# The order of two VectorE operations in a state-space mixer: scaling x by dt, and masking the decays

**Profiler page.** How to read it: one execution, slowest core, us unless ns; L and a number is a source line. 1 busy time by engine, 2 the same in 40 slices (tenths; PEclk the granted TensorE clock), 3 DMA queues, 4 the chain that set the end, 5 groups by cost and what they waited for, 6 DMA issues and landing times. The chain is left out here.

```text
span 3572.6 us, 57206 instructions
## 1 busy us (share of the span) xinstructions
PE 3343.3 (94%) x19408; PEld 2724.6 (76%) x19408; DVE 2353.4 (66%) x4228; ACT 2549.3 (71%) x4692; POOL 1749.2 (49%) x1618
## 2 busy tenths in 40 slices
PE   3399999999999999999999999999999999999957
PEld 3278877888788887888788887888778887888834
DVE  8366676666766677666766677666766667666658
ACT  2277777777777777777777777777778777777711
POOL 1154465445644465444644465444654465444534
PEclk7699999999999999999999999999999999999979
DMA  4532243333432344323433344233433344332232
GB/s 146 162 111 85 96 135 126 106 103 107 138 113 99 113 141 136 103 98 113 133 116 108 106 138 139 99 107 106 132 123 109 110 136 130 104 104 83 77 113 74
DMA packets 218392, 408.83 MB, mean 114 GB/s; under 512 B 24704, under 2 KB 86400, under 8 KB 217984
## 3 DMA queue, kind: packets, MB, share of 16 engines
q1 hardware_dynamic: 218112, 405.26, 34.7%
HBM read 353.79 MB, written 51.38 MB: 113 GB/s over the span
## 5 line engine op out<-in xcount | busy, mean ns | idle before, releaser
L665 PE MATMUL pA<-xT,Wc 128*128 128x512 f32 x6912 | 1709.7, 398 | 47.5 <-DMA xT<-scratch_xt 31.5
L665 PEld LDWEIGHTS pA<-xT,Wc 128*128 128x128 f32 x6912 | 1276.6, 189 | 339.0 <-issue 40.1
L724 PE MATMUL pO<-Wo,gT 128*128 128x512 f32 x3072 | 786.3, 405 | 0.0
L922 DVE SCALAR_TENSOR_TENSOR conv<-pA,par,conv 128x511 f32<-128x511 f32 (+2 forms) x960 | 711.5, 747 | 34.4 <-ACT conv L790 5.5
L724 PEld LDWEIGHTS pO<-Wo,gT 128*128 128x128 f32 x3072 | 564.8, 191 | 118.5
L830 ACT ACTIVATE S<-S,tok 128x128 f32<-128x128 f32 x2048 | 627.4, 389 | 8.4
L1045 POOL TENSOR_TENSOR xw<-xdt,tok 128x384 f32<-128x384 f32 x256 | 215.4, 842 | 812.8 <-DVE xdt L969 812.8
L1069 POOL TENSOR_TENSOR gT<-y,gT 128x512 fp32r<-128x512 f32 x256 | 332.4, 1299 | 445.9 <-ACT gT L863 445.9
L808 ACT ACTIVATE hsT<-conv 128x512 f32<-128x512 f32 x256 | 162.0, 633 | 398.3 <-DVE conv L922 398.3
L790 ACT ACTIVATE conv<-pA,par 128x512 f32<-128x512 f32 x320 | 245.4, 767 | 186.0 <-PE pA L665 186.0
L1060 POOL TENSOR_TENSOR y<-y,yi 128x384 f32<-128x384 f32 x256 | 260.8, 1019 | 218.1 <-DVE yi L985 218.1
(11 more groups left out here) (145 smaller groups left out, 3469.4 us busy)
## 6 DMA issues: line engine op xcount, KB each, us to landing
S<-scratch_cum SPq DMA_DIRECT2D x256, 512.0 KB, 3.7
xT<-scratch_xt SPq DMA_DIRECT2D x128, 512.0 KB, 5.3
EC<-scratch_ec SPq DMA_DIRECT2D x512, 96.0 KB, 2.8
raw<-in_wc SPq DMA_DIRECT2D x144, 256.0 KB, 2.7
scratch_acc<-acc SPq DMA_DIRECT2D x128, 256.0 KB, 3.1
acc<-scratch_acc SPq DMA_DIRECT2D x112, 256.0 KB, 3.4
raw<-in_wo SPq DMA_DIRECT2D x64, 256.0 KB, 2.6
scratch_xt<-i_xhl SPq DMA_DIRECT2D x16, 512.0 KB, 3.7
```

The source lines that it names most:

```text
L665: mm = pe.matmul(pA[n % 2][:, :], Wc[:, wl, j, k, :], xT[:, u % 2, xl, k, :], start=(m == 0), stop=(m == 3 * KT - 1))
L724: mm = pe.matmul(pO[c][:, :], gT[:, gl, c * P:(c + 1) * P], Wo[:, wl, p, :], start=(p == 0 and m == 0), stop=(p == XC - 1 and m == 2))
L922: ins = dve.scalar_tensor_tensor(out=conv[:, t % 2, s:], in0=pA[n % 2][:, 0:SEQ - s], scalar=tap_of(kind, q, TAPS - 1 - s), in1=conv[:, t ...
```

**Old kernel.**

| | before |
|---|---|
| median of 3 runs | 3568.98 us (3563.57 to 3569.86) |
| profiled execution: its own time | 3574.47 us |
| its span in the profile | 3572.6 us |
| mean granted TensorE clock, share of full speed | 0.974 |
| TensorE matmul (PE) busy | 3343.3 us (94%) |
| ScalarE (ACT) busy | 2549.3 us (71%) |
| VectorE (DVE) busy | 2353.4 us (66%) |
| GpSimd (POOL) busy | 1749.2 us (49%) |
| L955 scores, 256 of them | 359.6 us, 1405 ns each |
| L969 scaling x, 256 of them | 176.5 us, 689 ns each |
| L922 one tap of a convolution, 960 of them | 711.5 us, 747 ns each |

**Reference program.**

```python
cum = jnp.cumsum(dA.reshape(b, nc, CS, H), axis=2)
Ldec = jnp.exp(cum[:, :, :, None, :] - cum[:, :, None, :, :])
Ldec = jnp.where(mask[None, None, :, :, None], Ldec, 0.0)
scores = jnp.einsum('bcihn,bcjhn->bcijh', Cc, Bc) * Ldec * dtc[:, :, None, :, :]
y_intra = jnp.einsum('bcijh,bcjhp->bcihp', scores, xc)
...
states = jnp.einsum('bcjh,bcjhn,bcjhp->bchpn', dtc * dlast, Bc, xc)
...
y_inter = jnp.einsum('bcihn,bchpn->bcihp', Cc * jnp.exp(cum)[..., None], prev)
y = (y_intra + y_inter).reshape(b, l, H, P) + Dp[None, None, :, None] * x
...
g = y * jax.nn.silu(gate)
...
return g @ out_w.T
```

**Change tried.** In VectorE's instruction stream the scaling of x of pair k+1 stands ahead of the product of the decays and the scores of pair k+1. No operation, operand or wait is added or taken away.

```diff
@@ -1010,8 +1010,8 @@
                     if is_pair(k):
                         advance(k)
                     if is_pair(k + 1):
+                        scale_x(k + 1)
                         scores(k + 1)
-                        scale_x(k + 1)
                     if is_pair(k):
                         skip(k)
                         inherit(k)
```

**Estimate beforehand.** TensorE, busy 94% of the span, was taken to bound the mixer. Gate projection waits 60, plus exposed turn 20, minus earlier scaling of x 9, made about 71 us slower: 3640 us, between 3605 and 3690 us.

**Effect.** New time over old: 1.010, so slower.

The changed kernel takes 3602.29 us (3599.99 to 3603.9), against 3566.28 us of the kernel before on the same chip: 36 us or 1.0% slower, ratio 1.010 with a 95% interval of 1.0083 to 1.0118. Measured again later it took 3601.11 us against 3570.85 us, ratio 1.0091 (1.0074 to 1.0108).

The account below looks back on a forecast made before the run.

Parts of the forecast that it names:

- The main cause: Twice a unit, after the projections of B and C, the gate's projection waits for the later extra convolution: 55 to 75 us.
- the delay of a slot: VectorE's skip, inherit and convolutions start later by 1.22 us less 0.34 us idle, about 0.9 us, in nearly every slot.
- The scores of 2.12 us: Where one scores operation on VectorE takes 2.12 us, skip, inherit and the convolutions start 1.8 us later.
- The exposed turn in slots that prepare weights: VectorE is late there and the turn waits for its states, 29 times: some 0.8 us each, about 20 us.
- The 9.4 us to be had from an earlier scaling of x: Scaling x comes earlier where `across` waited for it, once a unit: 9.4 us back.
- the rival that was named: Pipeline absorbs the later convolutions, only the 9.4 us waits of `across` go: about 3560 us; faster by over 0.2%, chance 0.05.

**Why the prediction was wrong.**

The direction was right and so was the place, but the size was not: 3640 us was predicted, 71 us above the 3568.98 us known then and with 3605 us as the lower bound, and 3602.29 us were measured, 36 us above the 3566.28 us of the kernel before on that chip.

**The main cause** is the one that was forecast. TensorE bounds the mixer. Of the eight slots of a unit, two (p = 5 and 6) follow the projections of B and C, and there TensorE's projection of the gate already waited until VectorE's extra convolution, that of B or C, had read a bank. The scores now stand ahead of that convolution, which starts 0.49 us later, and TensorE waits that much longer: these slots went from 14.45 and 12.56 us to 14.95 and 13.06 us, 30.2 us in 62 slots, while the span grew by 29.4 us. With the old order put back in these slots alone the kernel took 3553.84 us against 3560.27 us of the one before; with the new order in these alone, 3589.12 us.

**The step that failed is the delay of a slot**, put at the 1.22 us of one scores operation less 0.34 us in which VectorE had been idle, "about 0.9 us", up to 1.2 us, and thus 55 to 75 us for 62 slots. It measured 0.49 us, and this term 30 us. Both numbers of the subtraction were off. What an operation adds to a chain is the time from its start to the next one's start, 1.13 us, not its 1.22 us of duration. And the slack was 0.64 us, not 0.34 us: 0.34 us was only the idle time shown ahead of the skip term, while one step further the inherited term had waited for the products across chunks, which ended at 1566.22 us, 0.03 us before it started. When skip came later, that second wait shrank too. With the scores cut to one head, 0.60 us from start to start, the extra convolution started as early as before the change and the loss was gone.

**The scores of 2.12 us** that were to make some slots 1.8 us late did not come. In the new place no scores took over 1.46 us; their mean fell from 1405 to 1220 ns. It is GpSimd's weighing of x, starting just behind them, that grew from 842 to 1755 ns; TensorE has no wait for it.

**The exposed turn in slots that prepare weights** was put at about 20 us, because VectorE would reach the next states later. It was oversized: TensorE's wait for the advanced states went from 43.9 to 48.0 us, and to 51.3 us in another execution of the changed kernel. Nor does it arise from exposing the turn in general, since with the new order everywhere but in the two slots that wait was 39.1 us. What loss there is goes back to the same two slots, in the seven units that prepare weights. With the new order left in these 14 slots and undone in the other 48, the kernel took 3581.63 us against 3570.85 us of the one before, some 17 us more than with all 62 undone, as two ratios taken on two chips have it. That is more than 14 times 0.49 us, and a term that the prediction didn't have is part of it: after a long wait for the states the granted clock fell in some of these units (0.50 behind a wait of 2.87 us), and the matmuls behind it took about twice as long.

**The 9.4 us to be had from an earlier scaling of x** came: the wait of the products across chunks for the scaled x is gone from the trace of the changed kernel. It did not occur once a unit, though: 7.5 of the 9.4 us lay in the seven units that prepare weights, and 17 of the 32 units had none. With all of the change but those two slots, the kernel was 6.4 us faster than before. So the rival that was named, that the pipeline absorbs the later convolutions, holds for three slots in four (194 of 256), and the loss in the others outweighs it.

By the rows of the two traces the sum is 30 + 4 - 9, or 25 us; the span grew by 29.4 and the median by 36 us. The same 19408 matmuls kept TensorE busy for 3343.3 us before and 3348.9 us after: in the first unit the granted clock went from 1.00 to 0.97, and among the seven that prepare weights it stayed at 1.00 in two before and in one after. These 5.6 us would fill the gap to the span, but they change from execution to execution: in another one of the changed kernel the matmuls took 3340.0 us and the span was 3597.0 us. What the median has beyond that isn't settled.

**What to carry to other kernels.**

To find what a moved operation delays, follow its engine from the new place to the first consumer that the bounding engine waits for, and add up every wait on that stretch, not only the next one: each shrinks before the consumer feels anything. Then count only the slots in which that consumer already ends last. A gap ahead of a wait is free room, so fill it with work that nobody waits for soon: here the scores of those two slots belong ahead of the scaling of x or behind the convolutions, and with the scaling first in all other slots the kernel was 0.2% faster than before either way. Where a delay makes TensorE wait for long, look at its granted clock behind the wait too.

**What the runs showed of the hardware.**

VectorE's scores and the GpSimd operations next to them hardly ran side by side in these traces: whichever came second lasted longer, by about the time that the first still needed. Before the change one scores operation took 2.12 us in place of 1.22 us, while GpSimd was at work. The timeline of GpSimd in the kernel before, at the time of the scores that start at 1574.04 us:

```profile
1572.52 1.30 POOL L1069 TENSOR_TENSOR gT<-y,gT 128x512 fp32r<-128x512 f32 x1 [3.12 <-ACT gT L863]
1573.77 1.30 POOL L1078 TENSOR_TENSOR ssq<-ssq,sq 128x512 f32<-128x512 f32 x1
```

GpSimd's second operation ends at 1575.07 us, and the scores end at 1576.16 us, 1.09 us later. After the change the scores start at 1576.21 us, ahead of GpSimd's weighing of x at 1576.37 us, and now it is that which takes 1.75 us and ends at 1578.12 us, 0.69 us after the scores. With the scores cut to one head, 0.68 us long, the weighing behind them took 1.22 us:

```profile
1555.09 1.22 POOL L1048 TENSOR_TENSOR xw<-xdt,tok 128x384 f32<-128x384 f32 x1 [6.20 <-DVE xdt L969]
```

Scores shorter by 0.54 us thus made it shorter by 0.53 us. GpSimd's spans in a profile are rough, but the means over 256 operations say the same, 842 ns before the change and 1755 ns after. The Trainium skill, "SBUF — State Buffer", section "Who interferes with whom", says that a VectorE instruction with two inputs in SBUF contends with a GpSimd instruction that reads SBUF, and that the order of issue decides who blocks. The trace agrees in both directions: the scores have two SBUF inputs, with a mean of 1405 ns where GpSimd's operations could come first and 1220 ns where the scores do.
